# Scores and maxima from scaled 16-bit parts in an attention kernel on 8 cores

## The chip, the cores and the metric

The kernel runs on all 8 cores of one Trainium2 chip, one program per core, without any exchange between cores. The metric is device microseconds of the slowest core. Before the change the median of three runs is 234.73 us (234.72 to 234.93). In all that follows PE is TensorE (matmuls; PEld are its weight loads), DVE is VectorE, ACT is ScalarE, POOL is GpSimd, and SP issues transfers.

## What is computed

```python
def ffn(x, w_gate, w_up, w_down):       # int8-like weights, times 1/127
    h = silu(x @ w_gate.T / 127) * (x @ w_up.T / 127)
    return h @ w_down.T / 127

x = z                                    # (1, 2048, 128)
x = x + 0.5 * ffn(layernorm(x))
y = layernorm(x)
q, k, v = (y @ w @ fc + b for w, fc, b in ((wq, fcq_w, fcq_b), (wk, fck_w, fck_b), (wv, fcv_w, fcv_b)))
# 16 heads of 64
out = softmax(q @ k.T / 8) @ v
x = x + out @ fco_w + fco_b
x = x + 0.5 * ffn(layernorm(x))
```

## The kernel before

Each core owns 256 of the 2048 tokens (its input is rotated so that they come first) and computes all keys and values itself. The head projections are folded: the per-head query matrix `MH` maps the core's own 64-wide queries `TQ` straight onto the 64-wide keys that all heads share, so a head's scores are `qp[head] @ K`. A **block** is two heads by 256 queries, that is 512 score columns; there are 8 blocks. A **step** is one block against 256 keys, 8 steps to a block and 64 in all.

Everything is kept to more than 16-bit accuracy by splitting numbers in two. `KK` holds the keys: their rounded value in rows 0 to 63, what rounding left in rows 64 to 127. `QQ` holds the rounded queries twice (rows 0 to 63 and again below), `QL` what rounding left, and under it two rows with the softmax shift in two parts; `K1` is the rounded keys again, and under them two rows of ones for the shift. All of these are 32-bit in a matmul's own rounded format (F32R). A step's scores (`scores`, L1219 to L1236) are two key tiles with two matmuls each: L1233 (`KK` against `QQ`, 128 rows) and L1234 (`K1` against `QL`, 66 rows). K, QL and QQ name these tiles in the trace; `banks` is PSUM.

The softmax shift is a bound per query that must be known before its block's scores. It comes from the **maxima**: for each block 16 units, each a matmul of 128 queries against 512 keys (`score_tile`, L1045) and a maximum over its 512 columns on DVE (L833, tile `pm`). After a block's last unit six small DVE operations (`shift_stage`) make the shift and its two parts, and four transfers write them into `QL`. For block 0 PE transposes them instead (step `nm`). Units run ahead of the scores: 16 + 3 before the first step, the rest between the pieces of the steps. Where two units stand next to each other in PE's order, `half_tile` (L1050) computes each with 64 rows of the array, one from `KK`, the other from a copy of the rounded keys in the lower half, `K_below` (L1056); the two run at the same time, and leave out what rounding left of the keys.

A step then goes: ACT takes the exponential twice, once rounded to 16 bits (`Ph`, L702) and once in full (`work`, L712, the name of the buffer `Pf`); POOL subtracts them (`Pl`, L540); PE multiplies values and sums: `products_hi` (L1278, `Ph`) and `products_lo_and_sums` (L1302, L1305, four narrow matmuls side by side). Score banks come in two sets, so the scores of step t wait for the exponentials of step t-2. At the end of a block PE's `out` job (L1262) applies the output projection.

PE's order in the loop is written out: a **double cycle** is four steps t to t+3 with the products of the four steps before, s = t-2: scores t, a unit, scores t+1, (a unit), products s, a unit, products s+1, a unit, scores t+2, a unit, products s+2, (out, in every second double cycle), scores t+3, products s+3, two units, the four `products_lo_and_sums`, two units. The other engines have lists in the same order. Each unit's matmul goes to one of two job banks and waits until DVE has emptied it.

Ahead of the loop the order is four lists written by hand (`TENSOR_BEFORE` and so on): `H0` are the FFN's hidden chunks, `D0` its down projections, `T0` and `T1` transposes, then `K`, `V`, `qp` (queries by head pair), `M` (units), `c` (the bias term of the shift). A list's step that fills PSUM takes one of four banks in turn, `FILLS` order, and waits until the fill four places earlier was emptied (`bank_and_use`, `give`).

```python
            def score_tile(full, block_, unit):
                chunk, tile = divmod(unit, TPB)
                return nc.tensor.matmul(full, every(QQ, QB * block_ + first_of(tile)), KK[:, tokens(chunk)], start=True, stop=True)
...
    n = FILLS.index((what, i))
    bank = n % GEN_BANKS
```

## Time and profile before

| | |
|---|---|
| median of three runs | 234.73 us |
| the profiled execution | 235.57 us, of which the slowest core's span is 233.4 us |
| spans of the 8 cores | 231.4 to 233.4 us |
| granted clock of PE | 0.999 to 1.000 on all cores |
| busy share of the span | PE 96%, ACT 75%, POOL 70%, DVE 67% |
| first score matmul of the loop | 60.57 us |

Busy is time in which an instruction ran; matmuls are pipelined, so PE counts as busy while several are under way, and how fast it moves is read from the distance of their starts. "Idle before" in square brackets is time in which the engine stood still, with what ended it. All rows below are of the slowest core, times from the start of its span.

### The profile page before, as it was taken

Reading aid. Unit: us, or ns where it says so; the run is one execution under the profiler, and the core shown is the slowest. Engines: PE = TensorE matmul, PEld = TensorE weight load, DVE = VectorE, ACT = ScalarE, POOL = GpSimd, SP = SyncE. Lnnn points to the kernel's source line nnn. Section 1 sums busy time; section 2 is a strip of 40 time slices with the busy share of each in tenths; the row PEclk is TensorE's granted clock in tenths of the full one; section 3 lists DMA queues with packets and bytes.
Section 4 is the critical chain, followed back from the end, with each engine's and each line's share of the span. In section 5 each row is a group of like instructions: output and inputs, shape, how many; then the busy total and the mean of one; then the engine's idle time right before and its main releaser. Section 6 shows DMA issues by size and latency. Waiting matters only on the chain.

```text
span 233.4 us, 4368 instructions; the slowest of 8 cores (231.4 to 233.4 us)
## 1 busy us (share of the span) xinstructions
PE 223.2 (96%) x1538; PEld 142.3 (61%) x1538; DVE 155.5 (67%) x373; ACT 175.3 (75%) x252; POOL 164.5 (70%) x128
## 2 busy tenths in 40 slices
PE   7899999999999999999999999999999999999972
PEld 7757678677664656557555665655656564545662
DVE  0699786998686577748747865875776575535442
ACT  2489999877895978688497857959777797997320
POOL 6346752817799789897968969888896986776010
PEclk9999999999999999999999999999999999999999
DMA  5870003253100000000000000000000000000000
GB/s 140 208 185 1 1 3 67 55 120 83 40 3 0 0 3 1 1 3 2 1 3 0 1 5 0 1 5 0 0 3 1 0 1 3 1 2 3 0 0 25
DMA packets 15240, 5.67 MB, mean 24 GB/s; under 512 B 9241, under 2 KB 14514, under 8 KB 15218
## 3 DMA queue, kind: packets, MB, share of 16 engines
q1 hardware_dynamic: 14274, 4.79, 10.5%
q10 hardware_dynamic: 944, 0.59, 1.0%
q8 instruction: 13, 0.21, 0.4%
q14 instruction: 9, 0.07, 0.1%
HBM read 3.09 MB, written 0.13 MB: 14 GB/s over the span
## 4 chain that ended last, share of the span: by engine, by line
PE 87%; DVE 4%; DMA 2%; ACT 2%; issue 2%; POOL 1%; POOLq 0%; ACTq 0%; DVEq 0%
PE banks L1233 14%; PE banks L1234 12%; PE banks L1302 12%; PE banks L1278 11%; PE banks L1048 9%; PE banks L1056 5%; PE banks L1041 5%; PE banks L1121 3%; PE banks L1262 3%; PE banks L1020 3%; DMA X<-in_z 2%; PE banks L1145 2%; PE banks L1157 2%; PE banks L1173 1%; PE banks L1200 1%
## 5 line engine op out<-in xcount | busy, mean ns | idle before, releaser
L540 POOL TENSOR_TENSOR Pl<-work,Ph 128x1024 f16<-128x1024 f32 (+1 forms) x63 | 126.3, 2029 | 23.1 <-ACT work L712 22.8
L833 DVE TENSOR_REDUCE pm<-banks 128x1 f32<-128x512 f32 x128 | 84.9, 687 | 38.1 <-PE banks L1056 23.4
L702 ACT ACTIVATE Ph<-banks 128x1024 f16<-128x1024 f32 x64 | 66.3, 1036 | 25.6 <-PE banks L1234 25.4
L712 ACT ACTIVATE work<-banks 128x1024 f32<-128x1024 f32 x63 | 65.6, 1041 | 0.6 <-POOL Pl L540 0.5
L1233 PE MATMUL banks<-QQ,KK 128*128 128x512 f32 x128 | 54.7, 428 | 1.1 <-DVE QL L898 0.5
L1234 PE MATMUL banks<-QL,K 66*128 66x512 f32 x128 | 50.8, 397 | 0.0
L1278 PE MATMUL banks<-Ph,TT 128*128 128x512 f16 x128 | 38.1, 384 | 0.0
L1048 PE MATMUL banks<-KK,QQ 128*128 128x512 f32 x80 | 36.7, 476 | 0.0
L1233 PEld LDWEIGHTS banks<-QQ,KK 128*128 128x128 f32 x128 | 24.2, 189 | 12.8 <-issue 5.4
L1302 PE MATMUL banks<-Pl,TT 128*32 128x512 f16 x256 | 31.0, 381 | 0.0
L1305 PE MATMUL banks<-Pl,ones 128*32 128x512 f16 x128 | 30.9, 381 | 0.0
L1305 PE MATMUL banks<-Ph,ones 128*32 128x512 f16 x128 | 30.9, 381 | 0.0
L1234 PEld LDWEIGHTS banks<-QL,K 66*128 66x128 f32 x128 | 24.3, 190 | 4.1
L1302 PEld LDWEIGHTS banks<-Pl,TT 128*32 128x32 f16 x256 | 11.2, 96 | 15.3 <-issue 5.0
L1048 PEld LDWEIGHTS banks<-KK,QQ 128*128 128x128 f32 x80 | 15.4, 196 | 7.8 <-issue 1.6
L1278 PEld LDWEIGHTS banks<-Ph,TT 128*128 128x128 f16 x128 | 7.8, 98 | 16.9 <-issue 13.9
L953 DVE TENSOR_TENSOR Pl<-work,Ph 128x512 f16<-128x512 f32 x11 | 9.8, 894 | 8.7 <-ACT work L712 7.5
L1312 PE MATMUL banks<-ident 128*128 128x128 f32 x90 | 13.7, 311 | 1.5 <-POOL ident L492 1.5
L1312 PEld LDWEIGHTS banks<-ident 128*128 128x128 f32 x90 | 12.7, 223 | 2.0 <-POOL ident L492 1.5
L1056 PE MATMUL banks<-K_below,QQ 64*128 64x512 f32 x24 | 12.1, 503 | 0.3 <-DVE pm L833 0.3
L1056 PE MATMUL banks<-KK,QQ 64*128 64x512 f32 x24 | 12.2, 508 | 0.0
L516 POOL TENSOR_SCALAR var_eps<-meanvar 128x4 f32<-128x4 f32 (+1 forms) x9 | 2.0, 227 | 14.3 <-DVE meanvar L759 13.9
(146 smaller groups left out, 309.0 us busy)
## 6 DMA issues: line engine op xcount, KB each, us to landing
X<-in_z SPq DMA_DIRECT2D x4, 256.0 KB, 7.2
QQ<-QQ SPq DMA_DIRECT2D x16, 64.0 KB, 2.0
fo_u<-in_fco_w SPq DMA_DIRECT2D x1, 512.0 KB
K<-KK SPq DMA_DIRECT2D x4, 128.0 KB, 2.3
...
QL<-shift_parts SPq DMA_DIRECT2D x28, 1.0 KB, 2.0
moved_sums<-fo_u SPq DMA_DIRECT2D x28, 1.0 KB, 2.0
...
```

The costliest lines, as they stand in the source:

```text
L540: nc.gpsimd.tensor_tensor(Pl[:, t % RING, part], Pf[:, t % 2, part], Ph[:, t % RING, part], ALU.subtract).then_inc(lo_ready, 1)
L702: nc.scalar.activation(Ph[:, t % RING, :].rearrange("p (k q) -> p k q", k=KPS), scores, ACT.Exp)
L712: nc.scalar.activation(Pf[:, t % 2, :].rearrange("p (k q) -> p k q", k=KPS), scores, ACT.Exp).then_inc(exp_done, 1)
L833: return nc.vector.reduce_max(pm[:, block_ % 2, tile, chunk:chunk + 1], full, AXX)
L1048: return nc.tensor.matmul(full, every(QQ, QB * block_ + first_of(tile)), KK[:, tokens(chunk)], start=True, stop=True)
L1056: return nc.tensor.matmul(full, every(QQ, QB * block_ + first_of(tile))[half(a), :], keys[half(a), tokens(chunk)], start=True, stop=True)
L1233: nc.tensor.matmul(S[t % 2][:, k, :], KK[:, keys], QQ[:, tokens(g)], start=True, stop=False)
L1234: last = nc.tensor.matmul(S[t % 2][:, k, :], K1[0:SCORE_ROWS, keys], QL[0:SCORE_ROWS, tokens(g)], start=False, stop=True)
L1278: nc.tensor.matmul(UB, TT[:, KPS * js + k, :, :].rearrange("p a d -> p (a d)"), Ph[:, s % RING, QB * k:QB * (k + 1)], start=js == 0 and k ...
L1302: nc.tensor.matmul(UB[rows, :], TT[:, KPS * js + k, 0, rows], lo, start=False, stop=final, skip_group_check=True)
L1305: last = nc.tensor.matmul(SUMB[32 * n:32 * (n + 1), :], ones16[:, :], part, start=first, stop=final)
L1312: nc.tensor.matmul(bank[:, 0:P], ident[:, :], ident[:, :], start=True, stop=True)
```

## The change

Keys, queries, what rounding left of them, and the two parts of the shift become 16-bit floats (F16) in place of F32R. So that they fit that format's range, keys and queries are scaled: `tallest` (DVE) takes the largest magnitudes of the weights, `ranges` (four transposes on PE, eight small operations on DVE) makes bounds and the factors, `scales` (one matmul on PE, three operations on DVE) spreads them over the partitions and scales `wk`. The exponentials undo the scaling through their `scale` operand, now a tile with one number per partition. `K_below`, its four transfers and `half_tile` go; every unit is one 128-row matmul. The shift's six stages become five.

```diff
-SHIFT_STAGES = 6
+SHIFT_STAGES = 5
...
-    "H0 4", "wvT 0", "T0 2", "H0 5", "D0 0", "H0 6", "H0 7", "T0 3", "H0 8", "fkT 0", "wvS 0", "D0 1", "H0 9",
-    "H0 10", "MH 0", "H0 11", "T1 0", "D0 2", "TQ 0", "V 0", "K 0", "qp 0", "D0 3", "MH 1", "T1 1", *maxima(0, 0, 2),
+    "H0 4", "wvT 0", "T0 2", "H0 5", "D0 0", "H0 6", "H0 7", "ranges 0", "T0 3", "H0 8", "fkT 0", "wvS 0", "D0 1", "H0 9",
+    "H0 10", "scales 0", "MH 0", "H0 11", "T1 0", "D0 2", "TQ 0", "V 0", "K 0", "qp 0", "D0 3", "MH 1", "T1 1", *maxima(0, 0, 2),
...
-        KK = sb("KK", [P, SEQ], F32R)
-        K1 = sb("K1", [P, SEQ], F32R)
+        KK = sb("KK", [P, SEQ], F16)
+        K1 = sb("K1", [P, SEQ], F16)
...
-        QQ = sb("QQ", [P, BLOCKS * QB], F32R)
-        QL = sb("QL", [P, BLOCKS * QB], F32R)
+        QQ = sb("QQ", [P, BLOCKS * QB], F16)
+        QL = sb("QL", [P, BLOCKS * QB], F16)
...
-                    sp.dma_start(K_below[half(1), tokens(i)].bitcast(F32), KK[0:DK, tokens(i)].bitcast(F32)
-                                 ).then_inc(k_below_written, 16)
...
-                nc.scalar.activation(Ph[:, t % RING, :].rearrange("p (k q) -> p k q", k=KPS), scores, ACT.Exp)
+                nc.scalar.activation(Ph[:, t % RING, :].rearrange("p (k q) -> p k q", k=KPS), scores, ACT.Exp, scale=scales[:, 2:3])
...
                 nc.scalar.activation(Pf[:, t % 2, :].rearrange("p (k q) -> p k q", k=KPS), scores,
-                                     ACT.Exp).then_inc(exp_done, 1)
+                                     ACT.Exp, scale=scales[:, 2:3]).then_inc(exp_done, 1)
...
+                elif what == "tallest":
+                    dve.wait_ge(fill_ready, 1)
+                    dve.wait_ge(watt_in, 16 * 4)
+                    nc.vector.tensor_reduce(tallest[:, 0:2], w_in[:, 0:2, :], AXX, ALU.max, apply_absolute_value=True)
+                    dve.wait_ge(fc_in["fkT"], 16)
+                    nc.vector.tensor_reduce(tallest[0:DK, 2:3], fk[:, :], AXX, ALU.max, apply_absolute_value=True)
+                    wait_emptied(dve, "fqT", 0)
+                    wait_emptied(dve, "biases", 0)
+                    nc.vector.tensor_reduce(tallest[:, 3:4], fqT[:, :, :].rearrange("p c d -> p (c d)"), AXX, ALU.max,
+                                            apply_absolute_value=True).then_inc(tallest_ready, 1)
+                elif what == "ranges":
+                    full = take(dve, what, i)[0:1, :].rearrange("o (n p) -> o n p", p=P)
+                    link(nc.vector.tensor_reduce(bounds[:, :], full, AXX, ALU.max))
+                    link(nc.vector.tensor_scalar(bounds[:, :], bounds[:, :], SMALLEST, None, ALU.max))
...
+                    nc.vector.reciprocal(scale_row[:, 0:2], ranges[:, :]).then_inc(free_of(what, i), 1)
+                elif what == "scales":
+                    nc.vector.tensor_copy(scales[:, :], take(dve, what, i)[:, 0:3]).then_inc(free_of(what, i), 1)
+                    wait_emptied(dve, what, i)
+                    nc.vector.tensor_scalar(wk_scaled[:, :], w_in[:, 1, :], scales[:, 0:1], None, ALU.mult)
+                    nc.vector.tensor_copy(TQ[DK:DK + 1, :], scales[DK:DK + 1, 1:2].to_broadcast([1, OWN])
+                                          ).then_inc(scales_ready, 1)
...
+                elif what == "ranges":
+                    pe.wait_ge(tallest_ready, 1)
+                    for n in range(4):
+                        last = transpose(full[0:1, P * n:P * (n + 1)], tallest[:, n:n + 1])
...
-                if len(found) < 2:
-                    for due in found:
-                        job(*due)
-                else:
-                    for rows, due in enumerate(found):
-                        job(*due, rows=rows)
+                for due in maxima_behind(cycle, slot):
+                    job(*due)
```

ACT's copies of `TQ` and of `key_bias` (in step `MH`), and PE's steps `K`, `c` and `qp`, now wait for `scales_ready`.

Three places of the order. First PE ahead of the loop, from the transposes of `T0 3` (XN) over the hidden chunk `H0 8` (XT, XTL) and the transposes `fkT` and `wvS` to `D0 1` (w_down); in brackets what a matmul waits for, where gen_free and a digit is the bank that it takes. Before:

```order
L1020 MATMUL banks<-ident,XN 128x128 [waits scalar_xn_ready,gen_free2]
L1020 MATMUL banks<-ident,XN 128x128 x3
L1041 MATMUL banks<-XT,w_t 128x512 [waits silu_ready,gen_free0]
L1041 MATMUL banks<-XTL,w_t 128x512
L1041 MATMUL banks<-XT,w_t 128x512 [waits h_ready]
L1041 MATMUL banks<-XTL,w_t 128x512
L1020 MATMUL banks<-ident,fk 128x64 [waits fkT_in,gen_free3]
L1020 MATMUL banks<-ident,fk 128x64 x7
L1020 MATMUL banks<-ident,wvT_scaled 128x64 [waits gen_free3,gen_free0]
L1121 MATMUL banks<-w_down,work 128x128 [waits h_lo_ready,gen_free1]
```

And now:

```order
L1064 MATMUL banks<-ident,tallest 1x128 [waits tallest_ready,gen_free2]
L1064 MATMUL banks<-ident,tallest 1x128 x3
L1064 MATMUL banks<-ident,XN 128x128 [waits scalar_xn_ready,gen_free3]
L1064 MATMUL banks<-ident,XN 128x128 x3
L1085 MATMUL banks<-XT,w_t 128x512 [waits silu_ready,gen_free0]
L1085 MATMUL banks<-XTL,w_t 128x512
L1085 MATMUL banks<-XT,w_t 128x512 [waits h_ready]
L1085 MATMUL banks<-XTL,w_t 128x512
L1064 MATMUL banks<-ident,fk 128x64 [waits fkT_in,gen_free0]
L1064 MATMUL banks<-ident,fk 128x64 x7
L1064 MATMUL banks<-ident,wvT_scaled 128x64 [waits gen_free3,gen_free1]
L1156 MATMUL banks<-w_down,work 128x128 [waits h_lo_ready,gen_free2]
```

The new step `ranges` stands ahead of `T0 3` and takes bank 2; `D0 1`, four fills later, took bank 1 and now takes bank 2 after it.

Second DVE in the same stretch, from `D0 0` (X) on. Before:

```order
L864 SCALAR_TENSOR_TENSOR X<-banks,X 128x512
L788 SCALAR_TENSOR_TENSOR Ph<-banks,sg 128x512 x2
L756 BN_STATS stats<-X 128x6 x4
L759 BN_AGGR meanvar<-stats 128x2 x4
L829 TENSOR_TENSOR XTL<-banks,XT 128x512
L788 SCALAR_TENSOR_TENSOR Ph<-banks,sg 128x512
L864 SCALAR_TENSOR_TENSOR X<-banks,X 128x512
```

And now:

```order
L875 SCALAR_TENSOR_TENSOR X<-banks,X 128x512
L891 TENSOR_REDUCE tallest<-w_in 128x2
L893 TENSOR_REDUCE tallest<-fk 64x1
L896 TENSOR_REDUCE tallest<-fqT 128x1
L801 SCALAR_TENSOR_TENSOR Ph<-banks,sg 128x512 x2
L769 BN_STATS stats<-X 128x6 x4
L772 BN_AGGR meanvar<-stats 128x2 x4
L840 TENSOR_TENSOR XTL<-banks,XT 128x512
L801 SCALAR_TENSOR_TENSOR Ph<-banks,sg 128x512
L901 TENSOR_REDUCE bounds<-banks 1x4
L902 TENSOR_SCALAR bounds<-bounds 1x4
L903 TENSOR_SCALAR ranges<-bounds 1x1
```

Three reductions come behind `D0 0`, and the eight operations of `ranges`, whose first three stand here, between `H0 8` and `D0 1`.

Third PE in the loop, the end of a double cycle: `products s+3` (Ph, TT), two units, and the first of the lower products. Before:

```order
L1278 MATMUL banks<-Ph,TT 128x512 [waits exp_done]
L1278 MATMUL banks<-Ph,TT 128x512
L1056 MATMUL banks<-KK,QQ 128x512 [waits job_free]
L1056 MATMUL banks<-K_below,QQ 128x512 [waits k_below_written,queries_written2,job_free]
L1302 MATMUL banks<-Pl,TT 32x512 [waits lo_ready,const_ready,gen_free3]
```

And now:

```order
L1322 MATMUL banks<-Ph,TT 128x512 [waits exp_done]
L1322 MATMUL banks<-Ph,TT 128x512
L1092 MATMUL banks<-KK,QQ 128x512 [waits job_free]
L1092 MATMUL banks<-KK,QQ 128x512 [waits queries_written2,job_free]
L1346 MATMUL banks<-Pl,TT 32x512 [waits lo_ready,const_ready,gen_free3]
```

The two units that ran side by side follow one another; the order is otherwise the same.

## Rows read from the trace of the kernel before

**Rows 1.** The profile's page, busy time of each engine, share and instructions.

```profile
PE 223.2 (96%) x1538; PEld 142.3 (61%) x1538; DVE 155.5 (67%) x373; ACT 175.3 (75%) x252; POOL 164.5 (70%) x128
```

**Rows 2.** Timeline, all engines, one double cycle without out: start us, us, engine, line.

```profile
118.65 8.45 POOL L540 TENSOR_TENSOR Pl<-work,Ph 128x1024 f16<-128x1024 f32 x4 [2.08 <-ACT work L712]
119.36 1.04 ACT L712 ACTIVATE work<-banks 128x1024 f32<-128x1024 f32 x1
...
120.46 0.52 PE L1233 MATMUL banks<-QQ,KK 128*128 128x512 f32 x1
...
121.54 0.61 PE L1278 MATMUL banks<-Ph,TT 128*128 128x512 f16 x2
...
122.07 0.51 PE L1056 MATMUL banks<-KK,QQ 64*128 64x512 f32 x1
...
122.51 0.39 PE L1302 MATMUL banks<-Pl,TT 128*32 128x512 f16 x2
...
124.35 0.51 PE L1056 MATMUL banks<-KK,QQ 64*128 64x512 f32 x1
...
124.79 0.51 PE L1233 MATMUL banks<-QQ,KK 128*128 128x512 f32 x1
...
126.04 1.02 ACT L702 ACTIVATE Ph<-banks 128x1024 f16<-128x1024 f32 x1 [0.98 <-PE banks L1234]
...
128.77 1.04 ACT L712 ACTIVATE work<-banks 128x1024 f32<-128x1024 f32 x1
```

**Rows 3.** The chain that ended last: out of two blocks in a row.

```profile
110.22 0.94 PE banks L1262 x8
...
130.16 0.93 PE banks L1262 x8
```

**Rows 4.** Timeline of PE ahead of the loop: first and last of four 16-bit matmuls.

```profile
29.94 0.38 PE L1041 MATMUL banks<-XT,w_t 128*128 128x512 f16 x1
...
30.59 0.38 PE L1041 MATMUL banks<-XTL,w_t 128*128 128x512 f16 x1
```

**Rows 5.** Timeline of ACT: two instructions without, two with a scale from a tile.

```profile
18.43 0.61 ACT L608 ACTIVATE sg<-banks 128x512 f32<-128x512 f32 x1
18.92 0.63 ACT L622 CAST work<-Ph 128x512 f16<-128x512 f32 x1
...
57.63 1.27 ACT L689 ACTIVATE GG<-banks,aback 128x512 f32<-128x512 f32 x2 [0.23 <-PE banks L1200]
```

**Rows 6.** Timeline of DVE ahead of the loop.

```profile
20.20 0.15 DVE L870 TENSOR_SCALAR asafe<-amax 128x1 f32<-128x1 f32 x1
20.39 0.16 DVE L871 RECIPROCAL arec<-asafe 128x1 f32<-128x1 f32 x1
...
22.57 0.69 DVE L864 SCALAR_TENSOR_TENSOR X<-banks,X 128x512 f32<-128x512 f32 x1 [0.19 <-PE banks L1121]
...
25.30 0.86 DVE L756 BATCH_NORM_STATS2 stats<-X 128x6 f32<-128x128 f32 x4
...
26.49 0.66 DVE L829 TENSOR_TENSOR XTL<-banks,XT 128x512 f16<-128x512 f32 x1
...
41.00 1.93 DVE L833 TENSOR_REDUCE pm<-banks 128x1 f32<-128x512 f32 x3
```

**Rows 7.** The chain that ended last, ahead of the loop: D0 1 and first scores.

```profile
26.26 1.45 PE banks L1121 x24
...
60.57 0.47 PE banks L1233
```

**Rows 8.** Busy time in two stretches: us, busy and instructions by engine, clock, DMA.

```profile
40.00:50.00 10.00, 10.00 (x50) 6.33 (x49) 9.79 (x23) 8.07 (x21) 6.01 (x8) 1.00 0.39 88
50.00:60.50 10.50, 10.03 (x79) 7.71 (x77) 8.93 (x21) 8.38 (x20) 6.15 (x10) 1.00 0.38 83
```

**Rows 9.** Timeline of PE: the longest gap behind the start, near the end.

```profile
224.95 0.41 PE L1020 MATMUL banks<-ident,XN 128*128 128x128 f32 x2 [1.30 <-DVE XN L765]
```

**Rows 10.** Busy time in the stretch of that gap, columns as in rows 8.

```profile
224.00:227.00 3.00, 1.94 (x16) 1.64 (x17) 1.03 (x3) 0.70 (x2) 0.17 (x1) 1.00 0.00 0
```

More of the change, by code:

```diff
@@ L30 @@
 T_RANGE = 32768.0
+K_RANGE = 512.0
+Q_RANGE = 32768.0
+SHIFT_UNIT = 32768.0
+SMALLEST = 1e-9
 OWN = SEQ // CORES
@@ L648, in around @@
                 elif what == "TQ":
-                    nc.scalar.copy(TQ[0:DK, :].rearrange("k (p u) -> k u p", u=OWN_TILES), take(
-                        act, what, i)[0:DK, 0:OWN].rearrange("k (u p) -> k u p", u=OWN_TILES)).then_inc(free_of(what, i), 1)
+                    act.wait_ge(scales_ready, 1)
+                    nc.scalar.activation(TQ[0:DK, :].rearrange("k (p u) -> k u p", u=OWN_TILES), take(
+                        act, what, i)[0:DK, 0:OWN].rearrange("k (u p) -> k u p", u=OWN_TILES), ACT.Copy,
+                                         scale=scales[0:DK, 1:2]).then_inc(free_of(what, i), 1)
                 elif what == "fkT":
@@ L665, in around @@
                     nc.scalar.activation(MH[:, own, :], full[:, :, 0:P], ACT.Copy, scale=DK ** -0.5)
-                    nc.scalar.copy(key_bias[:, own, :], full[:, :, P:HEAD_COLUMNS]).then_inc(free_of(what, i), 1)
+                    act.wait_ge(scales_ready, 1)
+                    nc.scalar.activation(key_bias[:, own, :], full[:, :, P:HEAD_COLUMNS], ACT.Copy,
+                                         scale=scales[0:DK + 1, 0:1]).then_inc(free_of(what, i), 1)
                 elif what == "wvS":
@@ L1048, in score_tile @@
                 return nc.tensor.matmul(full, every(QQ, QB * block_ + first_of(tile)), KK[:, tokens(chunk)], start=True, stop=True)
-            def half_tile(full, block_, unit, a):
-                if a == 1:
-                    pe.wait_ge(k_below_written, 16 * NTB)
-                chunk, tile = divmod(unit, TPB)
-                keys = (KK, K_below)[a]
-                return nc.tensor.matmul(full, every(QQ, QB * block_ + first_of(tile))[half(a), :], keys[half(a), tokens(chunk)], start=True,
-                                        stop=True)
             def around(what, i):
@@ L1127, in around @@
                     last = transpose(full[:, 0:P], w_in[:, 2:4, :].rearrange("p a d -> p (a d)"))
+                elif what == "ranges":
+                    pe.wait_ge(tallest_ready, 1)
+                    for n in range(4):
+                        last = transpose(full[0:1, P * n:P * (n + 1)], tallest[:, n:n + 1])
+                elif what == "scales":
+                    wait_emptied(pe, "ranges", 0)
+                    pe.wait_ge(const_ready, 5)
+                    last = nc.tensor.matmul(full[:, 0:3], ones[0:1, :], scale_row[:, :], start=True, stop=True)
                 elif what == "wvS":
@@ L1143, in around @@
                     wait_emptied(pe, "T1", i)
-                    pe.wait_ge(watt_in, 16 * 4)
-                    last = nc.tensor.matmul(full[0:DK, :], w_in[:, 1, :], X1T[:, own], start=True,
+                    pe.wait_ge(scales_ready, 1)
+                    last = nc.tensor.matmul(full[0:DK, :], wk_scaled[:, :], X1T[:, own], start=True,
                                             stop=True)
@@ L1249, in job @@
                         pe.wait_ge(queries_written[block_], 16 * 2)
-                    last = score_tile(full, block_, unit) if rows is None else half_tile(full, block_, unit, rows)
+                    last = score_tile(full, block_, unit)
                 elif kind == "sums":
```

77 lines of the change are left out of this document (45 added, 32 removed).

## The prediction

> **What bounds the kernel now.** The page comes first: PE is busy 96% of the span, and no other engine over 75% [rows 1]. Busy does not yet mean that PE sets the pace, so the timeline of one double cycle is read next [rows 2]. The reader is to follow two loops through it. One is PE's own work. The other runs over two engines: a step's second exponential ends (119.36 + 1.04 = 120.40), PE starts the scores that waited for it (120.46), then its products (121.54), two units (122.07), the lower products (122.51), two units (124.35) and the next scores (124.79); ACT, idle meanwhile, starts on these at 126.04 and ends the second of two steps at 128.77 + 1.04 = 129.81. That is 9.41 us, and PE had no gap in it: the two loops are equally long. In every second double cycle out stands between; a block of two lasts 130.16 - 110.22 = 19.94 us [rows 3], so a double cycle with out lasts 19.94 - 9.41 = 10.53, and there PE alone decides. POOL takes 8.45 for four steps [rows 2], 16.9 of 19.94 in a block, so it is the next bound, not far off. Ahead of the loop PE works without gaps and DVE is nearly full, 9.79 of 10 us [rows 8].
>
> **Removed: 32-bit operands.** In the same double cycle a 32-bit score matmul takes a slot of about (121.54 - 120.46) / 4 = 0.27 with the wait ahead of it. Four 16-bit matmuls in a row stand (30.59 - 29.94) / 3 = 0.217 apart [rows 4]. These are the two ends for the new slot; I take 0.217, because the row shows the very form, 128 rows by 512 columns of 16 bits with new weights each time. Two units side by side took 122.51 - 122.07 = 0.44 [rows 2], two in a row take 0.43: giving up `half_tile` costs PE nothing.
>
> The piece from one exponential's end to the next scores, at 16 bits:
> - scores 4 x 0.217 and 0.06 to start: 0.93, was 1.08
> - products 2 x 0.217: 0.43, was 0.53; the rest of the old time goes with the change of format between matmuls
> - two units 0.43, was 0.44
> - lower products: 8 slots, 1.74, was 1.84
> - two units 0.43, was 0.44
> - scores until ACT starts: 1.25 less 0.06 for three slots and 0.11 for the change of format, 1.08
>
> Sum 5.04 and 0.05 of signalling, was 5.64. A gain of 0.55 per double cycle so far.
>
> **Added: a scale from a tile, on 127 full-width exponentials and two halves.** ACT's instructions of 512 columns start 0.49 apart without it (18.43, 18.92); two with a tile as scale take 1.27 in all at 0.68 each, so they start 0.59 apart [rows 5]. I take 0.10 for each exponential. The ends are nothing (if it overlaps in a chain of exponentials) and 0.10; I know of no row that shows more. On the loop over two engines lie four exponentials, 0.40. The double cycle without out comes to 9.41 - 0.55 + 0.40 = **9.25**.
>
> With out PE decides. It runs through everything above up to the second scores (3.97), then four slots, a unit, four slots, and products, unit, products, unit: 3.97 + 0.87 + 0.22 + 0.87 + 0.43 + 0.22 + 0.43 + 0.22 = 7.23. Its third scores wait for an exponential of which the end comes at about the same 7.2. Then 0.93, a unit 0.22, products 0.43, out 0.94 [rows 3]: **9.75**, was 10.53. A block gains 0.16 + 0.78 = 0.94.
>
> Units are issued over 13 double cycles. The first is short of DVE, not of PE, and gains perhaps 0.5, since its pair of units no longer waits for two free banks at once; the other twelve are six blocks, 6 x 0.94 = 5.6. In the last six steps there are no units, and two exponentials follow one another without a gap; there the scale costs, from nothing to 12 x 0.10 = 1.2. I take 0.8. The loop gains 0.5 + 5.6 - 0.8 = **5.3**. POOL's 8.45 fits under 9.25.
>
> **Added: the scaling, ahead of the loop.** DVE: three reductions behind `D0 0`, which ends at 23.26. A 512-column reduction is followed 0.62 later by the next [rows 6]; `fqT` has 520 columns, 0.62; `fk` 1024, between the same 0.62 and twice it, I take 1.15; `w_in` 2 x 64, between a small operation's 0.19 [rows 6] and 0.62, I take 0.25. So `tallest` ends near 25.2. PE, due at `T0 3` before, waits for it. Then DVE does what it did before: four operations of 512 columns (0.61 each), the statistics (25.30 to 26.49, 1.2), and now the eight of `ranges`: 0.62 and some five links of 0.19, 1.6. That ends near 25.2 + 2.4 + 1.2 + 1.6 = 30.4.
>
> This decides, because of the order shown: `D0 1` takes the bank that `ranges` leaves only then. PE reaches it long before, and stands until 30.5; it stood at 26.26 [rows 7]. So PE is **4.3 late** there, and everything behind it in its order, `T1 0` and with it the keys, too. `scales` (one small matmul, three operations on DVE, 0.7) lies beside `D0 2` and adds 0.2 through ACT, whose `key_bias` and `TQ` wait for it and have the chunk `H0 11` queued behind them. 4.5 in all. The DMAs need no sum: four transfers fewer and the others half as large, none of them waited for.
>
> Some of it is won back before the first scores at 60.57. From 40 to 60.5 DVE is idle 0.21 + 1.57 = 1.8 of 20.5 us [rows 8], partly waiting for PE's units, which now take shorter slots. It can catch up by at most these 1.8, perhaps by nothing; I take 1.3. The first scores come **3.2** later, with 2.7 and 4.5 as ends.
>
> **Sum.** 3.2 - 5.3 = -2.1. The profiled execution took 235.57, 2.2 of it outside the span, and lies 0.84 above the median of the runs; I carry the difference over to the median: 234.73 - 2.1 = **232.6 us**.
>
> **Rivals.**
>
> *A, the scale is free* among exponentials. Then 9.25 becomes 8.85 six times and the end loses 0.8 less: 232.6 - 2.4 - 0.8 = 229.4. For it: it was measured on two instructions of another size only. Against: these stood in a row too [rows 5].
>
> *B, the stall slows the clock.* PE stands some 2.8 us ahead of `D0 1`. The longest gap behind the start is 1.30, and the clock around it stayed at 1.00, the 2.4 GHz level [rows 9, 10]; nothing in this trace shows a gap twice as long. If the clock falls to half, `D0 1` (1.45) and the two chunks behind it (8 x 0.217 = 1.7) take twice as long: 232.6 + 3.2 = 235.8, **slower**. It decides from the point at which the granted clock shows less than 1.00 behind the stall. The Trainium skill (TensorE: Matmul & The Clock Gate, Part 1: The HAM clock gate) states that an idle TensorE drops to half rate; by that rule B would come, if the stall is long enough, and no run here shows whether it is.
>
> *C, 16-bit operands shorten nothing*: the slot of scores is set by something else than the format, and stays. Then the loop over two engines only takes on 0.40, and with the change of format gone (about 0.3) a block changes by +0.1 - 0.3; six blocks -1, the end +0.8, the start +3.2, and without the won-back 1.3: 234.7 + 4.3 = 239.0. Against it stand rows 4.
>
> *D, matmuls follow much faster than rows 4.* The same page, section Back-to-back issue gap, gives about 131 ns for a sustained stream of 512 columns; the trace shows 217, and the measurement decides. In such a kernel POOL would be left as the bound: 16.9 per block in place of 19.94, six times, 3.0 x 6 = 18.2, less 3.2 and 0.8 as above: 234.7 - 18.2 + 4.0 = 220.5.
>
> **How the numbers follow.** About 0.2%, 0.47 us, is what a measurement of this kernel can tell from no change. The forecast has 0.64, with its own range 230.5 to 234.9 from the ends at the start and in the last steps; 0.09 of that lies within 0.47 of no change, 0.55 is faster. A has 0.13, B 0.12, C 0.06, D 0.01, and 0.04 is left for mixtures near no change, 0.03, or faster, 0.01. Faster: 0.55 + 0.13 + 0.01 + 0.01 = 0.70. Same: 0.09 + 0.03 = 0.12. Slower: B and C, 0.18. The range goes from A (229.4, and a little under) to B (235.8): 229.2 to 236.0, and leaves out C and D.
>
> **What would show it.** First scores near 63.8 of the span, with a stall of PE of near 2.8 us before `D0 1`, ended by DVE's `ranges`. Score and unit matmuls 0.217 apart. Exponentials that start 1.0 apart, not 0.91. A block of 19.0, with ACT's waits for scores still there in each double cycle. I am wrong in the main if first scores come within 1 us of 60.57, if a block is under 18.5 or over 19.6, or if the clock falls.

## The result, and the profile after

The changed kernel takes 248.27 us (median of four runs, 247.9 to 249.4), the kernel before 234.72 on the same chip: a ratio of 1.0586, 95% interval 1.055 to 1.0623. It is **slower** by 13.5 us, where the forecast was 2.1 us less (232.6) and its range ended at 236.0. Where an execution of some kernel fell in the chip's second, slower state, the times below leave it out. The profiled execution took 248.46 us; the slowest core's span is 246.5.

The page, busy times [rows 1] and the granted clock in 40 slices:

```profile
PE 223.5 (91%) x1544; PEld 117.4 (48%) x1544; DVE 171.5 (70%) x380; ACT 185.9 (75%) x252; POOL 163.2 (66%) x128
...
PEclk9999959999999959999999999999999999999999
```

PE's share falls from 96% to 91%, and the clock falls twice: one slice ahead of the loop and one early in it. DVE is busy 16 us longer; the forecast has some 4.3 us of that (`tallest` 2.0, `ranges` 1.6, `scales` 0.7) and no term for the rest.

**Ahead of the loop.** PE, timeline, where `D0 1` and the first scores stand [rows 7]:

```profile
25.21 0.60 PE L1064 MATMUL banks<-ident,tallest 128*1 128x128 f32 x4 [1.06 <-DVE tallest L896]
...
32.10 2.74 PE L1156 MATMUL banks<-w_down,work 128*128 128x128 f16 x24 [4.29 <-DVE scale_row L910]
34.63 0.63 PE L1085 MATMUL banks<-XT,w_t 128*128 128x512 f16 x1
35.06 0.63 PE L1085 MATMUL banks<-XTL,w_t 128*128 128x512 f16 x1
...
69.49 0.38 PE L1277 MATMUL banks<-QQ,KK 128*128 128x512 f16 x1 [1.02 <-DVE QL L942]
```

DVE and POOL in the same stretch, from the end of `H0 8` on:

```profile
28.58 0.67 DVE L901 TENSOR_REDUCE bounds<-banks 1x4 f32<-1x512 f32 x1
29.28 0.16 DVE L902 TENSOR_SCALAR bounds<-bounds 1x4 f32<-1x4 f32 x1
...
29.61 1.06 DVE L906 SCALAR_TENSOR_TENSOR query_terms<-bounds 1x1 f32<-1x1 f32 x1
30.71 1.07 DVE L908 TENSOR_TENSOR ranges<-query_terms 1x1 f32<-1x1 f32 x1
...
31.89 0.15 DVE L910 RECIPROCAL scale_row<-ranges 1x2 f32<-1x2 f32 x1
...
29.51 2.26 POOL L540 TENSOR_TENSOR work<-Ph,work 128x512 f16<-128x512 f32 x2
```

The stall at `D0 1` is where the forecast put it, ended by `ranges`. But two operations on a single number take 1.06 and 1.07 us, and each ends where one of POOL's two subtractions does (29.51 + 2.26/2 = 30.64, and 31.77). A third operation with two inputs, L909, came when POOL's subtractions were over and took 0.15. Behind the stall PE's matmuls are 0.43 apart, twice 0.217. One more small operation of the change lies just ahead of the first scores: the copy `first_shift` (L940, 128 x 8) took 0.53 us and ended at 67.30, where an operation of POOL ended at 67.27. It was not tested by itself.

**In the loop.** The first double cycle: POOL, then DVE's shift stages of block 1, then what waited for them:

```profile
79.09 6.30 POOL L549 TENSOR_TENSOR Pl<-work,Ph 128x1024 f16<-128x1024 f32 x3
...
81.63 0.16 DVE L806 TENSOR_REDUCE shift<-tops 128x4 f32<-128x8 f32 x1
...
81.82 1.52 DVE L822 TENSOR_SCALAR shift_parts<-shift 128x4 f16<-128x4 f32 x1
...
83.38 2.03 DVE L824 SCALAR_TENSOR_TENSOR shift_parts<-shift,shift_parts 128x4 f16<-128x4 f32 x1
...
86.07 0.61 PE L1092 MATMUL banks<-KK,QQ 128*128 128x512 f16 x1 [3.23 <-DVE pm L844]
...
88.42 1.11 ACT L715 ACTIVATE Ph<-banks,scales 128x1024 f16<-128x1024 f32 x1 [5.69 <-PE banks L1278]
```

The two stages that make the shift's parts hold DVE for 3.55 us; the reduction ahead of them, on a tile of the same size, takes 0.16. DVE's maxima queue behind them, PE's units wait for banks (3.23), ACT for scores (5.69), and the clock falls again. The windows of both places, columns as in [rows 8] (busy us and instructions of PE, PEld, DVE, ACT and POOL, then the granted clock and DMA):

```profile
30.00:35.00 5.00, 2.90 (x25) 2.69 (x26) 2.10 (x5) 0.00 (x0) 1.77 (x2) 0.60 0.00 0
35.00:40.00 5.00, 5.00 (x21) 2.43 (x20) 3.71 (x14) 2.72 (x7) 1.30 (x3) 0.72 0.01 3
80.00:90.00 10.00, 6.77 (x47) 2.41 (x45) 7.32 (x10) 4.31 (x5) 5.39 (x3) 0.78 0.03 0
90.00:100.00 10.00, 10.00 (x65) 4.01 (x64) 5.54 (x9) 7.80 (x9) 8.11 (x4) 0.88 0.01 2
```

Then a double cycle with out, a block later [rows 3]: out, DVE's stage again, the units behind it, and from there two exponentials:

```profile
123.97 1.10 PE L1306 MATMUL banks<-GG,fo_u 128*128 128x128 f32 x8
...
127.26 1.55 DVE L824 SCALAR_TENSOR_TENSOR shift_parts<-shift,shift_parts 128x4 f16<-128x4 f32 x1
...
128.97 0.89 PE L1092 MATMUL banks<-KK,QQ 128*128 128x512 f16 x2
...
130.77 1.11 ACT L715 ACTIVATE Ph<-banks,scales 128x1024 f16<-128x1024 f32 x1 [2.35 <-PE banks L1278]
131.78 1.11 ACT L725 ACTIVATE work<-banks,scales 128x1024 f32<-128x1024 f32 x1
```

The two units take 0.73 to the next scores (129.70) where 0.43 was forecast. Exponentials start 1.01 apart, not 0.91 [rows 2].

Where the time went, by the starts of exponentials in the slowest core of each trace (before, after): first scores 60.57, 69.49, +8.9; from there to step 2, +0.2; steps 2 to 10, 20.3 and 25.0, +4.7; steps 10 to 50, five blocks, 100.0 and 100.8, +0.8; steps 50 to 63, 26.9 and 27.2, +0.4; what follows, -1.9 (in the slowest core of before it took 1.3 longer than in six of its other cores). Sum +13.1, the difference of the spans.

### The profile page after: what moved, and what is told of

Its sections match the earlier page's. It is cut to its first block, busy times and chain, and to the rows that moved or that the text cites. A ratio compares the mean times of both kernels' runs of the same rounds, so it can differ in the third digit from the quotient of the medians.

```text
span 246.5 us, 4365 instructions; the slowest of 8 cores (244.0 to 246.5 us)
## 1 busy us (share of the span) xinstructions
PE 223.5 (91%) x1544; PEld 117.4 (48%) x1544; DVE 171.5 (70%) x380; ACT 185.9 (75%) x252; POOL 163.2 (66%) x128
## 4 chain that ended last, share of the span: by engine, by line
PE 54%; DVE 19%; ACT 8%; issue 7%; DMA 5%; SPq 4%; POOLq 0%; POOL 0%; DVEq 0%; ACTq 0%
PE banks L1092 7%; PE banks L1346 7%; DVE pm L844 6%; PE banks L1277 6%; PE banks L1278 5%; PE banks L1322 5%; PE banks L1085 4%; PE banks L1156 4%; PE banks L1356 4%; ACT Ph L715 4%; DMA moved_sums<-fo_u 3%; DVE shift_parts L824 3%; ACT work L725 3%; SPq L483 3%; PE banks L1064 3%
## 5 line engine op out<-in xcount | busy, mean ns | idle before, releaser
L549 POOL TENSOR_TENSOR Pl<-work,Ph 128x1024 f16<-128x1024 f32 (+1 forms) x63 | 125.8, 2020 | 30.5 <-ACT work L725 30.1
L715 ACT ACTIVATE Ph<-banks,scales 128x1024 f16<-128x1024 f32 x64 | 72.3, 1129 | 24.6 <-PE banks L1278 24.6
L725 ACT ACTIVATE work<-banks,scales 128x1024 f32<-128x1024 f32 x63 | 71.3, 1132 | 0.7 <-POOL Pl L549 0.7
L1277 PE MATMUL banks<-QQ,KK 128*128 128x512 f16 x128 | 49.7, 388 | 4.5 <-DMA QL<-shift_parts 1.9
L1092 PE MATMUL banks<-KK,QQ 128*128 128x512 f16 x128 | 46.0, 389 | 6.1 <-DVE pm L844 4.1
L1278 PE MATMUL banks<-QL,K 66*128 66x512 f16 x128 | 49.6, 388 | 0.0
L1322 PE MATMUL banks<-Ph,TT 128*128 128x512 f16 x128 | 38.1, 384 | 0.0
L1092 PEld LDWEIGHTS banks<-KK,QQ 128*128 128x128 f16 x128 | 12.1, 101 | 29.5 <-DVE pm L844 11.0
L1277 PEld LDWEIGHTS banks<-QQ,KK 128*128 128x128 f16 x128 | 12.8, 100 | 25.3 <-ACT work L725 7.8
L1278 PEld LDWEIGHTS banks<-QL,K 66*128 66x128 f16 x128 | 12.7, 99 | 12.4 <-issue 1.1
L524 POOL TENSOR_SCALAR minus_mean<-meanvar 128x4 f32<-128x4 f32 x6 | 1.4, 238 | 20.2 <-DVE meanvar L772 20.1
L617 ACT ACTIVATE sg<-banks 128x512 f32<-128x512 f32 (+1 forms) x15 | 8.3, 555 | 7.7 <-PE banks L1085 6.7
L824 DVE SCALAR_TENSOR_TENSOR shift_parts<-shift,shift_parts 128x4 f16<-128x4 f32 x8 | 11.4, 1419 | 0.1
```

What stands on the lines that cost most here:

```text
L549: nc.gpsimd.tensor_tensor(Pl[:, t % RING, part], Pf[:, t % 2, part], Ph[:, t % RING, part], ALU.subtract).then_inc(lo_ready, 1)
L715: nc.scalar.activation(Ph[:, t % RING, :].rearrange("p (k q) -> p k q", k=KPS), scores, ACT.Exp, scale=scales[:, 2:3])
L725: nc.scalar.activation(Pf[:, t % 2, :].rearrange("p (k q) -> p k q", k=KPS), scores, ACT.Exp, scale=scales[:, 2:3]).then_inc(exp_done, 1)
L824: done = nc.vector.scalar_tensor_tensor(shift_parts[:, 1, :], shift[:, :], 1.0 / SHIFT_UNIT, shift_parts[:, 0, :], ALU.mult, ALU.subtract)
L1277: nc.tensor.matmul(S[t % 2][:, k, :], KK[:, keys], QQ[:, tokens(g)], start=True, stop=False)
L1278: last = nc.tensor.matmul(S[t % 2][:, k, :], K1[0:SCORE_ROWS, keys], QL[0:SCORE_ROWS, tokens(g)], start=False, stop=True)
```

## The experiments

Theory: DVE's operations with two inputs in SBUF, and some with one, wait while a POOL instruction is under way; this and the stall at `D0 1` made the change slow, and the scale tile ate what was left. All ratios are against the kernel before on the same chip.

**1. Shift parts by reductions.** In the changed kernel:

```diff
-SHIFT_UNIT = 32768.0
+SHIFT_UNIT = 1.0
...
-SHIFT_STAGES = 5
+SHIFT_STAGES = 6
...
-done = nc.vector.tensor_scalar(shift_parts[:, 0, :], shift[:, :], 1.0 / SHIFT_UNIT, None, ALU.mult)
-done = nc.vector.scalar_tensor_tensor(shift_parts[:, 1, :], shift[:, :], 1.0 / SHIFT_UNIT, shift_parts[:, 0, :], ALU.mult, ALU.subtract)
+done = nc.vector.tensor_reduce(shift_parts[:, 0, :], shift[:, :, 0:1], AXX, ALU.max)
+done = nc.vector.tensor_reduce(shift[:, :, 1], shift_parts[:, 0, :].unsqueeze(2), AXX, ALU.max, negate=True)
+done = total(shift_parts[:, 1, :], shift[:, :, :])
```

> The changed kernel, with the two parts of the shift made by reductions again (three stages in place of two; the unit of the shift is 1 in place of 32768, which the numbers of this input allow). Theory (a DVE operation with two inputs in SBUF, or a plain TENSOR_SCALAR on SBUF, waits until POOL's subtraction is over): the three stages take about 0.16 us each, PE's idle time of 3.2 us in the first double cycle of the loop and the half clock behind it go, and the first four steps take about 20.2 us in place of 25.5; out double cycles come from 10.5 down to between 9.75 and 10.5. In all 5.4 to 9.9 less than the changed kernel: 238.4 to 242.9 us. Rival (writing 16-bit numbers is what is slow in these stages): the stages that write them stay at 1 to 2 us and the time stays at 247 to 249.

Measured: 241.5 us, 1.0286 (1.0262 to 1.0311), 6.8 less. Groups of instructions, of the changed kernel and of this one (busy us, mean ns):

```profile
L824 DVE SCALAR_TENSOR_TENSOR shift_parts<-shift,shift_parts 128x4 f16<-128x4 f32 x8 | 11.4, 1419 | 0.1
L822 DVE TENSOR_SCALAR shift_parts<-shift 128x4 f16<-128x4 f32 x8 | 4.2, 521 | 0.3
```

```profile
L806 DVE TENSOR_REDUCE shift_parts<-shift 128x4 f16<-128x8 f32 x8 | 1.3, 161 | 0.3
...
L822 DVE TENSOR_REDUCE shift_parts<-shift 128x4 f16<-128x4 f32 x8 | 1.3, 158 | 0.3
```

Both write 16 bits in 0.16 us, so the format is not what is slow. Steps 2 to 10 take 19.1 in place of 25.0, five blocks 98.6 in place of 100.8.

**2. `ranges` behind `D0 1` on PE.** One list entry moves:

```diff
-"H0 6", "H0 7", "ranges 0", "T0 3", "H0 8", "fkT 0", "wvS 0", "D0 1", "H0 9",
+"H0 6", "H0 7", "T0 3", "H0 8", "fkT 0", "wvS 0", "D0 1", "ranges 0", "H0 9",
```

> The changed kernel, with PE's step ranges behind D0 1 in place of ahead of T0 3, so that D0 1 takes the next bank and does not wait for the eight operations on DVE. Theory (the stall of 4.3 us at D0 1 and the half clock behind it are the 8.9 us at the start): PE's D0 1 starts near 27, the clock stays at 1.00, first scores at 61.5 to 63, in all about 7 less: 240.5 to 242.5 us. Rival (the work added on DVE sets the start, wherever PE waits): first scores at 66 or later, 245 us or more.

Measured: 243.26 us, 1.0378 (1.0318 to 1.0438), 5.0 less. `D0 1` starts at 26.3 to 27.6 on the eight cores, first scores at 63.8 to 65.7: between the two, and the time a little over the expected range. PE now stands at `scales`, whose numbers come from the same delayed operations (on DVE, L902 took 1.02 us here and L906 0.93):

```profile
32.93 0.35 PE L1171 MATMUL banks<-scale_row,ones 1*128 1x3 f32 x2 [1.69 <-issue]
```

All eight cores stand 1.69 us there. On four of them, the slowest among them, the clock falls behind it, on four it does not; the windows are of core 5 and of core 3:

```profile
35.00:40.00 5.00, 5.00 (x41) 3.99 (x40) 2.96 (x12) 3.26 (x7) 1.70 (x4) 0.76 0.01 3
35.00:40.00 5.00, 4.97 (x44) 3.51 (x41) 3.46 (x14) 4.84 (x11) 2.52 (x7) 1.00 0.00 0
```

First scores follow `D0 1` by 38.1 to 38.2 us where it falls, by 37.0 where it does not, and by 34.4 in the kernel before. So the place of `ranges` in PE's list is worth 5 us, and the work on DVE does set part of the start.

**3. Both.** The diffs of 1 and 2 in one kernel.

> Both edits together. If the two causes are separate, their gains add: 231 to 236 us, first scores at 61.5 to 63, the first four steps in 20.2 us, no stretch of the loop with a clock under 0.95. If one stands in for the other (a loop that is late catches up by itself), less than the sum: over 237 us.

Measured: 237.26 us, 1.0108 (1.0061 to 1.0155): 11.0 less than the changed kernel, nearly the sum (11.8), so the two causes are separate. The time lies 1.3 over the expected range all the same, just where the rival had it: first scores come at 63.6 to 65.1, not at 61.5 to 63, and on five of the eight cores the clock falls behind the wait at `scales` again. Still 1% slower than before.

**4. No tile scale.** As 3, with

```diff
-link(nc.vector.tensor_tensor(ranges[:, 1:2], query_terms[:, 0:1], query_terms[:, 1:2], ALU.mult))
+link(nc.vector.reciprocal(ranges[:, 1:2], ranges[:, 0:1]))
...
-... ACT.Exp, scale=scales[:, 2:3])
+... ACT.Exp)
```

> As the run before, and queries are scaled by the inverse of the keys' factor, so that scores come out unscaled and the exponentials have no scale operand (this holds while the bounds leave room, as with this input). Theory (the tile as scale costs 0.10 us for each exponential, and these lie on the loop over two engines): exponentials start 0.91 apart again, a double cycle without out lasts 8.9 to 9.0 in place of 9.38, the last six steps take 0.8 to 1.2 less; in all 3 to 6.5 us less than the run before: 226 to 232. Rival (the loop is held by PE or POOL and the exponentials have room): under 1 us less.

Measured: 233.51 us, 0.9942 (0.992 to 0.9964), 3.75 less than 3. The gain is the expected one; the expected time, counted from the forecast of 3, is missed by 1.5. The edit also takes one delayed operation out of `ranges`, but first scores stay (63.6 to 65.0). A double cycle without out takes 9.02. PE of core 6, from the scores that wait for an exponential (ended at 159.41 + 1.04 = 160.45) to the next:

```profile
160.50 0.39 PE L1279 MATMUL banks<-QQ,KK 128*128 128x512 f16 x1
...
161.39 0.59 PE L1324 MATMUL banks<-Ph,TT 128*128 128x512 f16 x2
161.82 0.59 PE L1094 MATMUL banks<-KK,QQ 128*128 128x512 f16 x2
162.34 0.39 PE L1348 MATMUL banks<-Pl,TT 128*32 128x512 f16 x2
...
164.19 0.61 PE L1094 MATMUL banks<-KK,QQ 128*128 128x512 f16 x2
164.63 0.38 PE L1279 MATMUL banks<-QQ,KK 128*128 128x512 f16 x1
```

Scores, products and the second units are as forecast (0.89, 0.43, 0.44). The first units and the lower products take 0.52 and 1.85, forecast 0.43 and 1.74: about 0.1 is lost at each change between 128-column matmuls and four narrow ones (starts 0.31 apart, where 0.21 to 0.22 is usual), though all are 16-bit now. In the double cycle with out (10.25) PE also waits for the bank that out filled, which DVE empties in 1.26 us:

```profile
152.34 0.38 PE L1094 MATMUL banks<-KK,QQ 128*128 128x512 f16 x1
153.00 0.39 PE L1094 MATMUL banks<-KK,QQ 128*128 128x512 f16 x1 [0.28 <-DVE X L960]
```

**5. Keeping PE at work in the stall.**

```diff
+if (what, i) == ("D0", 1):
+    pe.wait_ge(silu_ready, 8)
+    keep_warm(gate_banks[1], 38)
```

> The changed kernel, with 38 idle matmuls of 128 columns (on the unit matrix, into a bank that nobody reads) ahead of PE's D0 1, where it stands still for 4.3 us. Theory (the half clock behind the stall costs extra): D0 1 still starts near 32.1, but the clock stays at 1.00, D0 1 takes 1.5 in place of 2.74, the chunks behind it have slots of 0.217 in place of 0.427 (8 x 0.21 = 1.7); first scores about 3 earlier, near 66.5, and the time 245.0 to 245.8 us. Rival (what the clock loses is won back before the first scores, since DVE sets the pace there): first scores within 1 us of 69.5, time over 247 us.

Measured: 252.78 us, 1.0756 (1.0717 to 1.0795), slower. The number of matmuls was wrong: 32-bit matmuls run twice (76 records here), the 38 took 8.75 us, and `D0 1` started at 35.6 to 36.4. Five blocks in the loop also took 102.6 to 105.9 us, against 100.3 to 100.8 in the changed kernel; why is not shown. Yet from `D0 1` to first scores it took 34.6 to 34.8, against 36.3 to 37.4 in the changed kernel. Hence 9.

**9. The same with 19.** 

> The changed kernel with 19 idle matmuls ahead of D0 1 (32-bit ones, which run twice: 38 records of 0.113 us, 4.3 us), where the run with 38 of them ran for 8.7 us and so kept D0 1 back itself. Theory (half clock behind the stall): D0 1 starts at 32.0 to 32.4 with the clock at 1.00 and first scores follow 34.6 to 34.8 later, as in the run with 38, in place of 37.4: first scores near 66.8, 2.7 earlier than in the changed kernel; the time 245 to 246, unless the loop falls into other waits for POOL (which the longer fill showed: up to 249). Rival: D0 1 to first scores over 36.

Measured: 245.26 us, 1.0436 (1.0395 to 1.0477), 3.0 less than the changed kernel. PE on core 2, the slowest, and two windows of core 0:

```profile
28.30 4.51 PE L1359 MATMUL banks<-ident 128*128 128x128 f32 x38
32.67 1.51 PE L1159 MATMUL banks<-w_down,work 128*128 128x128 f16 x24
```

```profile
30.00:35.00 5.00, 5.00 (x53) 4.10 (x51) 2.90 (x6) 0.90 (x3) 1.79 (x2) 1.00 0.02 3
35.00:40.00 5.00, 5.00 (x47) 3.76 (x46) 3.77 (x15) 3.98 (x11) 1.71 (x4) 1.00 0.00 0
```

The stall is as long, the clock stays at 1.00 (2.4 GHz), and first scores follow `D0 1` by 34.6 to 34.9. The half clock (1.2 GHz) cost up to 2.8 us by itself.

The same run separates the second fall of the clock. All eight cores stand 3.2 us in the first double cycle, as in the changed kernel; on four of them the clock falls behind it (core 2, first row), on four it stays (core 5, second row):

```profile
80.00:90.00 10.00, 6.78 (x27) 2.30 (x20) 6.73 (x7) 4.31 (x5) 4.77 (x3) 0.67 0.03 0
80.00:90.00 10.00, 6.69 (x31) 2.86 (x31) 7.70 (x10) 5.47 (x6) 5.83 (x4) 1.00 0.04 2
```

Steps 2 to 10 take 22.2 us where it stays and 23.6 to 24.9 where it falls. So of the 5.9 us that experiment 1 takes away there, up to 2.7 are the half clock, and some 3 the waits themselves (22.2 against 19.1).

**6. The two stages alone, in the kernel before.** 32-bit, factor 1, five stages in place of six, all else as before:

```diff
-done = nc.vector.tensor_reduce(shift_parts[:, 0, :].bitcast(F32R), shift[:, :, 0:1], AXX, ALU.max)
...
-done = total(shift_parts[:, 1, :], shift[:, :, :])
+done = nc.vector.tensor_scalar(shift_parts[:, 0, :].bitcast(F32R), shift[:, :, 0], 1.0, None, ALU.mult)
+done = nc.vector.scalar_tensor_tensor(shift_parts[:, 1, :], shift[:, :, 0], 1.0, shift_parts[:, 0, :], ALU.mult, ALU.subtract)
```

> The kernel before (32-bit, half_tile, K_below), in which only the two parts of the shift are made as the changed kernel makes them: a TENSOR_SCALAR and a SCALAR_TENSOR_TENSOR on SBUF, 32-bit, by a factor of 1, in place of three reductions. Theory (they wait for POOL's subtraction, whatever the format): each of the two takes up to 2 us in the loop; the first double cycle gets 3 to 5.4 us longer, with a stall of PE and a granted clock under 1.00 behind it, and out double cycles 0.3 to 0.75 longer: 239 to 244 us. Rival (the 16-bit output or the scaled arithmetic is the slow thing): the two take under 0.3 us each and the time is 234.5 to 235.2 us.

Measured: 253.41 us, 1.0766 (1.0725 to 1.0806): 18 us for two operations of 128 x 4, more than expected.

```profile
L811 DVE SCALAR_TENSOR_TENSOR shift_parts<-shift,shift_parts 128x4 f32<-128x4 f32 x8 | 14.2, 1776 | 0.1
L809 DVE TENSOR_SCALAR shift_parts<-shift 128x4 fp32r<-128x4 f32 x8 | 11.7, 1466 | 0.3
```

Here both wait in every block (1.8 and 2.1 us), the units that run side by side wait for both banks, and a double cycle with out lasts 12.8 in place of 10.5.

**7. Tile scale alone, in the kernel before** (a tile of ones):

```diff
-... ACT.Exp)
+... ACT.Exp, scale=one_scale[:, 0:1])
```

> The kernel before, in which only the scale of the exponentials comes from a tile of ones. Theory (0.09 to 0.10 us for each, on the loop over two engines): exponentials start 1.00 apart, a double cycle without out takes 9.77 in place of 9.41, those with out the same 10.5 since PE decides there; six times 0.36 and 0.8 to 1.2 in the last six steps, 3.0 to 3.4: 237.7 to 238.1 us. If out double cycles get longer as well, up to 240. Rival (the scale is free in a chain): 234.5 to 235.2 us.

Measured: 237.16 us, 1.0088 (1.0056 to 1.0119), 2.1 more. Exponentials take 1128 and 1132 ns on average in place of 1036 and 1041; a double cycle without out 9.73. Less than expected, more than nothing.

**8. No scaling at all**: as 4, with

```diff
-"tallest 0", "ranges 0", "scales 0" (in the lists)
...
-last = nc.tensor.matmul(full[0:DK, :], wk_scaled[:, :], X1T[:, own], start=True,
+last = nc.tensor.matmul(full[0:DK, :], w_in[:, 1, :], X1T[:, own], start=True,
```

and plain copies for `TQ` and `key_bias`.

> The run with reduced shift parts, ranges behind D0 1 and no tile scale, from which the whole scaling is taken as well: no tallest, ranges, scales, and 16-bit parts of the keys and queries as they are (this input's numbers fit). Theory (what is left late at the start, 3.5 us, is the scaling's eight operations on DVE with PE waiting for scales): first scores at 59.5 to 60.7 as before the change, the loop as in the run with scaling, 146.5 us from the first scores to the last exponential: 229.0 to 230.3 us. Rival (units in 16 bits or the lists' order make the start late without the scaling too): first scores at 62 or later, 231.5 us or more.

Measured: 227.66 us, 0.9683 (0.9655 to 0.9712), **faster than both** the kernel before and the changed one, and 1.3 us under the expected range. First scores at 59.2 to 60.2. It rests on this input's magnitudes.

**10. A quick scaling**: the keys' factor 1/b alone, with b the largest magnitude of `wk`; queries take b. On 4:

```diff
-(the eight operations of ranges)
+link(nc.vector.tensor_reduce(scale_row[:, 1:2], full, AXX, ALU.max))
+nc.vector.reciprocal(scale_row[:, 0:1], scale_row[:, 1:2])
...
-"H0 4", "wvT 0", "T0 2", ... "D0 1", "ranges 0", "H0 9", "H0 10", "scales 0",
+"H0 4", "wvT 0", "ranges 0", "T0 2", ... "D0 1", "H0 9", "scales 0", "H0 10",
```

> A version with scaling that takes the found costs away: the keys' factor alone (1/b with b the largest magnitude in wk; queries take b, so scores come out unscaled), two transposes and two DVE operations for it, early (behind wvT), scales behind H0 9, shift parts by reductions, no tile scale. Theory: no stall of PE ahead of the loop, first scores 0.5 to 1.5 later than without scaling (59.6), the loop as there (146.3): 228.2 to 229.2 us. Rival (any work on DVE ahead of the loop moves the start one for one and meets POOL's subtractions): first scores at 62 or later, over 230 us.

Measured: 230.46 us, 0.9798 (0.9736 to 0.986), first scores at 61.3 to 62.4: between the two, with the time on the rival's side. PE stood for `tallest`, which DVE ended at 19.52, so `ranges` came too early in its list:

```profile
19.62 0.38 PE L1052 MATMUL banks<-ident,tallest 128*1 128x128 f32 x2 [1.06 <-issue]
```

**11. Units apart in double cycles with out**, on 8:

```diff
 for n in range(4):
     products_lo_and_sums(s + n)
...
+    if n == 1:
+        for due in held:
+            job(*due)
```

> The unscaled version; in double cycles with out, the second of the two units behind products s+3 stands behind two of the four lower products, so that PE does not wait for the bank that out left (DVE empties it at 1.26 us, PE waits 0.4). Theory (an out double cycle is set by PE and this wait is what it has over the sum of its slots): 0.4 less for the wait, 0.2 more for two more changes of format, six or seven times: 1.2 to 1.4 less, 226.2 to 226.6 us, out double cycles 10.05 in place of 10.28. Rival (something else ends there, POOL's subtractions at 8.4 of 9.0 us): within 0.4 of 227.7.

Measured: 226.83 us, 0.9649 (0.9612 to 0.9686); double cycles with out 10.05 in place of 10.28. The trace agrees with the theory; the time is a little over the expected one, and the gain of 0.8 lies within the intervals.

**12. `half_tile` back**, on 8, in 16 bits:

```diff
+K_below = sb("K_below", [P, SEQ], F16)
...
+    for rows, due in enumerate(found):
+        job(*due, rows=rows)
```

> The unscaled version with the lower copy of the keys and half_tile given back, in 16 bits: where two units stand together they run side by side with 64 rows each. Prediction's step (two side by side 0.44, two in a row 0.43, so giving up the copy costs nothing): the same time within 0.6 us, 227.1 to 228.3. Rival (side by side is faster in 16 bits, a pair in 0.3 or less): 0.13 or more for each of two pairs in 13 double cycles, 3 us or more less: under 225 us. Second rival (the pair waits until both banks are free): slower by 1 to 3 us, 228.7 to 231.

Measured: 227.12 us, 0.9658 (0.9616 to 0.97), not separated from 8. In the trace a pair takes 0.33, not 0.43:

```profile
139.61 0.39 PE L1100 MATMUL banks<-KK,QQ 64*128 64x512 f16 x1
139.62 0.39 PE L1100 MATMUL banks<-K_below,QQ 64*128 64x512 f16 x1
139.94 0.39 PE L1286 MATMUL banks<-QQ,KK 128*128 128x512 f16 x1
```

A double cycle without out lasts 8.81 there, against 9.02.

**13. POOL in halves**, in the changed kernel: each 1024-column subtraction as two of 512.

```diff
-nc.gpsimd.tensor_tensor(Pl[:, t % RING, part], Pf[:, t % 2, part], Ph[:, t % RING, part], ALU.subtract)
+for half_ in (slice(0, QB), slice(QB, KPS * QB)):
+    last = nc.gpsimd.tensor_tensor(Pl[:, t % RING, half_], Pf[:, t % 2, half_], Ph[:, t % RING, half_], ALU.subtract)
```

> The changed kernel, in which POOL subtracts each step's remainder in two instructions of 512 columns in place of one of 1024; the shift's TENSOR_SCALAR and SCALAR_TENSOR_TENSOR stay. Theory (DVE's operation is held until the POOL instruction that is under way ends, and gets in between two): no wait of the two longer than 1.3 us in place of up to 2.05, their mean near half of before; less at the first double cycle and in each out double cycle: 244.5 to 247.5 us. Rival (DVE's operation runs slowly as long as POOL has work, whatever the length of its instructions): waits of up to 2 us stay, 248 us or more.

Measured: 244.32 us, 1.0429 (1.0399 to 1.0459), 4 less than the changed kernel, just under the expected range, although POOL is busy 8 us longer. The number of stages, which 1 and 6 change along with the forms, stays here:

```profile
L826 DVE SCALAR_TENSOR_TENSOR shift_parts<-shift,shift_parts 128x4 f16<-128x4 f32 x8 | 5.6, 701 | 0.1
L824 DVE TENSOR_SCALAR shift_parts<-shift 128x4 f16<-128x4 f32 x8 | 3.3, 410 | 0.3
```

The longest of these operations takes 1.11 us, where it was 2.05. So DVE's operation is held until the POOL instruction under way ends, and gets in before the next.

**14. Together**: 10 with `ranges` behind `H0 5` (and `tallest` ahead of `biases` on DVE), 11, and 12 for the other pairs.

```diff
-"H0 4", "wvT 0", "ranges 0", "T0 2", "H0 5", "D0 0",
+"H0 4", "wvT 0", "T0 2", "H0 5", "ranges 0", "D0 0",
```

> The quick scaled version with ranges behind H0 5 on PE (where tallest is done) in place of behind wvT, plus the split units in double cycles with out, plus half tiles for the pairs elsewhere. If the three add up: first scores at 60.2 to 61.2 in place of 62, out double cycles 10.05, those without out 8.81: 225.4 to 227.0 us. Rival (PE was not waiting for tallest but DVE is late there anyway): first scores near 62, 227.5 us or more.

Measured: 226.61 us, 0.9662 (0.9639 to 0.9685), with scaling and no slower than the unscaled ones. First scores at 60.2 to 61.5.

## Why the prediction was wrong, step by step

The steps 8, 4, 3, 1 and the change itself form a ladder. In ratios times 234.7: 16-bit formats without scaling -7.4; the scaling's work ahead of the loop +6.1; the tile scale +3.9; `ranges` ahead of `D0 1` +4.2; the shift's two stages +7.0. Sum +13.8, the result. The two terms ahead of the loop contain, on some cores, the half clock behind a wait of PE.

- **The step that failed: the shift had no term.** The prediction counted the matmuls, the exponentials and the scaling, but said nothing of the shift's five stages in place of six, so two operations of another kind stood at nothing. They cost 7 us (experiment 1; alone in the kernel before, 18), by waiting for POOL (6, 13) and, in the first double cycle, by the half clock behind the stall that this made (9). The loop, forecast 5.3 us shorter, came out 6.1 longer; experiment 1 takes 8.1 of these 11.4 back. A sign stood in the trace of before, unread: DVE's own share of the subtraction, two inputs in SBUF, took 894 ns on average at L953 and 682 for the same shape at L928. The three at L953 that began while POOL's subtraction was under way took 1.12 to 1.66 us.

```profile
L953 DVE TENSOR_TENSOR Pl<-work,Ph 128x512 f16<-128x512 f32 x11 | 9.8, 894 | 8.7 <-ACT work L712 7.5 <-PE banks L1305 1.1
L928 DVE TENSOR_TENSOR Pl<-work,Ph 128x512 f16<-128x512 f32 x2 | 1.3, 682 | 0.0
```

- **The eight operations of `ranges`** were priced at 0.62 for the first and 0.19 a link. Six came near that; two waited for POOL at 1.06 and 1.07. So `D0 1` started at 32.10, not 30.5. The place and the cause of the stall were right, as was the end of `tallest` (24.39 + 0.68 = 25.07).
- **Rival B** came true as a mechanism: the stall halved the clock. It was priced at 3.2 and cost up to 2.8. But it was given only the stall ahead of the loop; the one in the first double cycle halved it too, at up to 2.7 (9). The Trainium skill (TensorE: Matmul & The Clock Gate, Part 1: The HAM clock gate) has TensorE at half rate when idle. In the changed kernel all eight cores agree, behind 4.29 and behind 3.23 us of idle PE, and before shows 1.00 behind 1.30 [rows 9, 10]. But the same idle time was followed by either level: 3.2 us in 9, 1.69 in 2.
- **Won back before the first scores: nothing**, where 1.3 was taken. From `D0 1` to first scores it takes 34.4 before, 34.6 to 34.9 at full clock (9).
- **Tile scale**: right. 0.09 to 0.10 each; 2.4 + 0.8 = 3.2 was the forecast, 2.1 (7) and 3.75 (4) were measured. Rival A is out. The Trainium skill (ScalarE: Activation LUTs, What ACT_TABLE_LOAD costs) gives about 93 ns for such an operand; the traces show 91 to 92 (1128 - 1036, 1132 - 1041).
- **16-bit matmuls**: the slot of 0.217 [rows 4] was right, so rival C is out, and D's 0.131 (the Trainium skill, TensorE: Matmul & The Clock Gate, Back-to-back issue gap) was not seen anywhere: in the 16-bit kernels full matmuls start at least 0.214 apart. The gain was put too high: without the scale 9.02 and 10.25 per pair of double cycles, against 8.85 and 9.75. The missing 0.2 are the changes to narrow matmuls, which the prediction took for a price of the format; the wait for out's bank (about 0.4) had no term.
- **Giving up `half_tile` costs PE nothing**: true against the 32-bit pair (0.44), not against the 16-bit pair, 0.33 (12).
- **The block of 19.0** (over 19.6 was named as wrong in the main, as was a clock that falls) became 20.2 on average over five (100.8 / 5). With reductions (1) it is 19.7, without the scale as well (4) 19.4.

Experiment 14 gains 3.4% with a scaling, so it was the forms of a few small operations, their places and the tile scale, not 16-bit parts as such, that made the change slow. Its scaling is a smaller one, though: the keys' factor and its inverse, where the change bounds keys and queries each by themselves, and it has `half_tile` back and the units apart. That the full scaling could be as fast is not shown.
